# Causal attention in FP32 on one core: triangles of a long and a short group share chunks, output products in batches of eight chunks with strip-wise score matmuls between them

## The chip, the cores and the metric

The kernel runs on one core of one Trainium2 chip. Five engines matter: TensorE (PE) does matmuls and transposes, VectorE (DVE) and ScalarE (ACT) read its results from PSUM, GpSimd (POOL) masks diagonals, and SyncE (SP) issues the transfers. The metric is the device time of one execution in microseconds (us).

## What is computed

The input x has 4 sequences of 2048 tokens of width 256. It is normalised; the output is x plus an attention part and a small mixture of experts. The change touches the attention alone, which has 16 heads of width 16:

```python
q, k, val = (proj(Wq), proj(Wk), proj(Wv))
R_hat = (1.0 + jnp.exp(vv)) / (1.0 + jnp.exp(vv - wv * R))
scores = jax.nn.relu(jnp.einsum('bhqd,bhkd->bhqk', q, k)) * R_hat[None]
causal = jnp.triu(jnp.ones((n, n), dtype=bool), k=1)
scores = jnp.where(causal[None, None], -jnp.inf, scores)
attn = jax.nn.softmax(scores / np.sqrt(hd).astype(x.dtype), axis=-1)
ctx = jnp.einsum('bhqk,bhkd->bhqd', attn, val)
return ctx @ Wo + bo
```

`R` is the distance of two tokens, so the factor `R_hat` depends on the distance and the head.

## The kernel before

The program has three parts. `decay_table` writes the factors of each head to memory, `ffn_and_projections` makes the experts' output and the heads' q, k and v, and `attention`, from about 1694 us on, is where the change lies. The first two parts are the same in both kernels.

`attention` goes through 64 units `u`, one for each sequence and head; below a unit is called a head. The 2048 queries are 16 tiles of 128, in four groups `q` of four tiles (`QUAD`); tile `t = 4q + r` sees keys 0 to 128(t+1). The groups come in the order 3, 0, 2, 1. Counted in blocks of 128 queries by 128 keys, a head has 136.

A block goes through five steps:

1. Score matmuls (`score`, L862, BF16, three parts of q and k stacked in the contraction). They are made by slots of up to 1024 keys of one tile, in pieces of up to 512 keys, 24 slots a head. Two slots of PSUM are used in turn.
2. DVE (`scale`, L800) multiplies a slot by the factors, writes it to `rows` in SBUF and keeps the row's maximum; after a tile's last slot and one slot more, `less_max` (L809) takes the maximum off the whole row. POOL (L734) masks the diagonal block.
3. PE transposes (`transposed`, L877, FP32) the blocks by chunks into one of three PSUM banks. A chunk is a key block with the four tiles of a group. Near the diagonal there are fewer tiles: the last four key blocks of a group have 4, 3, 2 and 1, and the last two share a chunk. A head has 36 chunks.
4. ACT (`exponent`, L741) takes the exponential of a chunk into one of `NPROB` = 8 buffers `probs`.
5. PE makes the output products (`output`, L892, FP32). The stationary operand is v of 32 columns (16 of v, one of ones for the sum), the moving one a block of `probs`, and tile r of a group writes PSUM partitions 32r to 32r+31, called strip r here. All of a head accumulates in one bank. Each FP32 product is two matmuls in the trace, so a full chunk is eight of them.

Then ACT copies the sums out (`accumulated`, L754), PE transposes them (`folded`, L900, once a head), ACT copies that (`folded`), and DVE inverts and normalises (L813, L818). Every third head PE also transposes and projects finished contexts of the sequence before (L907, L918), and DVE adds (L827).

The order of the work on each engine is written out by tables that Python computes. PE's is: for each chunk c its transposes, then the score slots of `slots_after[c]`, then, at every fourth chunk, the output products of a batch of `BATCH` = 4 chunks, of which the last is two chunks old (`LAG_P` = 2), then fold, context and projection work. `slots_after` lets the scores run ahead of the transposes by `LEAD` = 76 blocks:

```python
while made < NS and key_blocks[made] <= t_blocks + LEAD and row_free(made - 2) < c:
    slots_after[c].append(made)
    made += 1
```

Each engine executes in order. PE waits before the first matmul of a slot until the slot two earlier is scaled (`scaled`), before a chunk's transposes for the rows (`row_done`, `diag_done`) and for the bank (`t_read`), and before a chunk's output products for its exponential (`t_read`). DVE waits for each slot's scores (`s_psum`).

Of the kernel before, what the change touches and what calls it, by code (L numbers as in the profile page):

```python
# [8 lines left out]
ACT = mybir.ActivationFunctionType  # L9

P = 128
# [8 lines left out]
G = 512  # L20
# [466 lines left out]
QUAD = 4  # L487
NQ = QT // QUAD
SLOT = 1024
CHUNK = QUAD * P  # L490
QW = 32
ROWS = 8 * HD
MASKED = -1e30
SM_SCALE = 1.0 / HD ** 0.5
TABLE = P - 1 + N
NU = B * H
NTB = 3
NPROB = 8
NTOP = 32


def attention(nc, q_parts, k_parts, v_dram, y_dram, table, wo, ident, out):

    ctx = ExitStack()
    with ctx:  # L505
# [22 lines left out]
        ACC = 4 + NTB  # L528
# [13 lines left out]
        inv_done, normed = sem("inv_done"), sem("normed")  # L542
        projected = sem("projected")

        order = [q for i in range(NQ // 2) for q in (NQ - 1 - i, i)]
        tiles, slots, chunks = [], [], []
        for u in range(NU):
            for q in order:
                for r in range(QUAD):
                    t = QUAD * q + r  # L550
                    slots += [(len(tiles), k, min(SLOT, (t + 1) * P - k)) for k in range(0, (t + 1) * P, SLOT)]
                    tiles.append((u, q, r))
# [3 lines left out]
        NS, NC = len(slots), len(chunks)  # L556
        tile_at = {uqr: n for n, uqr in enumerate(tiles)}
# [5 lines left out]
        chunk_at = {(u, q, k): c for c, (u, q, blocks) in enumerate(chunks) for k, r in blocks}  # L563
        last_of_quad = {(u, q): c for c, (u, q, blocks) in enumerate(chunks)}
# [5 lines left out]
        def row_free(s):  # L570
            n, k0, kn = slots[s]
            u, q, r = tiles[n]
            return chunk_at[u - 1, q, (k0 + kn) // P - 1] if u else -1

        freed = [max([-1] + [row_free(x) for x in range(max(0, s - 8), s)]) for s in range(NS)]

        BATCH, LAG_P, LAG_E, LAG_F = 4, 2, 1, 4
        LEAD = 76
        batch_after = {c: range(c - LAG_P - BATCH + 1, c - LAG_P + 1) for c in range(BATCH - 1 + LAG_P, NC, BATCH)}
        batch_after[NC - 1] = range(max(max(ks) for ks in batch_after.values()) + 1, NC) if NC - 1 not in batch_after else range(min(batch_after[NC - 1]), NC)  # L580
        output_at = {k: c for c, ks in batch_after.items() for k in ks}
        evac_after, fold_after, ctx_after, proj_after = {}, {}, {}, {}
        for u in range(NU):
            for half in range(2):
                c = output_at[last_of_quad[u, order[2 * half + 1]]]
                evac_after.setdefault(min(c + LAG_E, NC - 1), []).append((u, half))
            fold_after.setdefault(min(c + LAG_F, NC - 1), []).append(u)
        evacs_before = {c: sum(output_at[last_of_quad[u, order[2 * half + 1]]] < c for u in range(NU) for half in range(2)) for c in batch_after}
# [8 lines left out]
        slots_after, made = {-1: []}, 0  # L597
        while key_blocks[made] <= LEAD:
            slots_after[-1].append(made)
            made += 1  # L600
        made_at = {-1: made}
        t_blocks = 0
        for c in range(NC):
            slots_after[c] = []
            while made < NS and key_blocks[made] <= t_blocks + LEAD and row_free(made - 2) < c:
                slots_after[c].append(made)
                made += 1
            t_blocks += len(chunks[c][2])
            made_at[c] = made
        assert made == NS  # L610
        norm_before, add_after = {}, {}
# [28 lines left out]
        def bank_of(kind, i):  # L640
            return ps[:, 4 + ring_at[kind, i] % NTB, :]
# [7 lines left out]
        LOADS = 5  # L649
# [88 lines left out]
        def _(act_e):  # L738
            def read(kind, i, dst, src, func, scale=1.0):
                act_e.wait_ge(t_psum, ring_at[kind, i] + 1)  # L740
                nc.scalar.activation(dst, src, func, scale=scale).then_inc(t_read, 1)  # L741

            def exponent(c):
                m = len(chunks[c][2])
                if c >= NPROB:
                    act_e.wait_ge(pv_done, c - NPROB + 1)
                read("chunk", c, probs[c % NPROB][:, 0:m * P], bank_of("chunk", c)[:, 0:m * P], ACT.Exp, SM_SCALE)

            def accumulated(u, half):
                q0, q1 = sorted(order[2 * half:2 * half + 2])  # L750
                if u >= 2 and half == 0:
                    act_e.wait_ge(t_psum, ring_at["fold", u - 2] + 1)
                act_e.wait_ge(pv_done, max(batch_after[output_at[last_of_quad[u, order[2 * half + 1]]]]) + 1)
# [94 lines left out]
        def _(pe):  # L848
            mm = nc.tensor.matmul
            pe.wait_ge(consts, 2)  # L850

            def score(s, i):
                n, k0, kn = slots[s]
                u, q, r = tiles[n]
                t, k = QUAD * q + r, k0 + i * G
                wd = min(G, kn - i * G)
                if i == 0:
                    if s == first_slot[u]:
                        pe.wait_ge(qk_in[u % 2], 16 * LOADS * (u // 2 + 1))
                    if s >= 2:  # L860
                        pe.wait_ge(scaled, s - 1)
                ins = mm(ps[:, 2 * (s % 2) + i, 0:wd], qx[u % 2][:, t * P:(t + 1) * P], kx[u % 2][:, k:k + wd], start=True, stop=True)  # L862
                if (i + 1) * G >= kn:
                    ins.then_inc(s_psum, 1)

            def transposed(c):
                u, q, blocks = chunks[c]
                n = tile_at[u, q, QUAD - 1]
                if blocks[0][0] == 0:
                    pe.wait_ge(row_done, n + 1)  # L870
                if blocks[-1][0] >= QUAD * q:
                    pe.wait_ge(diag_done, n + 1)
                wait_for_bank(pe, "chunk", c)
                pieces = [(s, i) for s in slots_after[c] for i in range((slots[s][2] + G - 1) // G)]
                bank = bank_of("chunk", c)
                for i, (k, r) in enumerate(blocks):
                    last = nc.tensor.transpose(bank[:, i * P:(i + 1) * P], rows[q][:, r, k * P:(k + 1) * P], ident[:])  # L877
                    if i + 1 == len(blocks):
                        last.then_inc(t_psum, 1)
                for s, i in pieces:  # L880
                    score(s, i)

            def output(c):
                u, q, blocks = chunks[c]
                if blocks[0][0] == 0:
                    if c == first_chunk[u]:
                        pe.wait_ge(vx_done, u + 1)
# [3 lines left out]
                for i, (k, r) in enumerate(blocks):  # L891
# [30 lines left out]
            for s in slots_after[-1]:  # L922
                for i in range((slots[s][2] + G - 1) // G):
                    score(s, i)
            for c in range(NC):
                transposed(c)
                for k in batch_after.get(c, ()):
# [114 lines left out]
```

## Time and profile before

| | |
|---|---|
| median of 3 runs | 4098.67 us (4098.4 to 4099.44) |
| the profiled execution | 4097.44 us |
| its span, first to last instruction | 4095.7 us |
| mean granted TensorE clock | 0.993 of full speed |
| PE busy | 3916.2 us, 96% of the span |
| DVE busy | 2800.9 us, 68% |
| ACT busy | 1690.9 us, 41% |
| POOL busy | 842.9 us, 21% |

A share of busy time is a mean over the whole span, and matmuls overlap in the trace (one of 109 ns in the stream is shown with 272 ns). How long PE needs for a group of matmuls is therefore read from the start of the group to the start of the next one, in the timeline. In the timeline "x32" counts the instructions that a row merges.

### The profile page before, as it was taken

How to read it: one execution, taken by the hardware profiler on the slowest of the kernel's cores; microseconds unless marked ns; L12 is line 12 of the kernel's file. 1: busy time of each engine (PE TensorE's matmuls, PEld its weight loads, DVE VectorE, ACT ScalarE, POOL GpSimd, SP SyncE). 2: the span in 40 equal slices, each digit the busy share in tenths (PEclk: the TensorE clock that was granted, in tenths of full speed). 3: DMA queues.
4: the chain of work that ended last, by engine and by line, in shares of the span. 5: the costliest groups of instructions: out<-in, count | busy, mean ns of one | idle time of the engine just before them, and what ended most of it. 6: DMA issues, size and time to landing. Idle time of an engine off the chain costs nothing. (4 is left out here: it accounts for less than half of the span.)

```text
span 4095.7 us, 88280 instructions
## 1 busy us (share of the span) xinstructions
PE 3916.2 (96%) x34048; PEld 2660.4 (65%) x34048; DVE 2800.9 (68%) x5593; ACT 1690.9 (41%) x3217; POOL 842.9 (21%) x1486
## 2 busy tenths in 40 slices
PE   5999999999999999699999999999999999999998
PEld 2555555555555555477777777777777777777777
DVE  3444444444444443499999988889888889888886
ACT  2222222222222221155555555555555555555554
POOL 1333333333333333011111111111111111111110
PEclk9999999999999999799999999999999999999999
DMA  3100100110100000321222212222222223222221
GB/s 97 32 31 31 31 31 31 31 31 31 31 31 31 31 26 26 118 59 52 62 63 63 60 59 71 68 66 80 61 74 70 60 70 84 62 64 64 74 70 36
DMA packets 111171, 221.11 MB, mean 54 GB/s; under 512 B 8160, under 2 KB 85472, under 8 KB 102624
## 3 DMA queue, kind: packets, MB, share of 16 engines
q1 hardware_dynamic: 106672, 210.29, 17.5%
q8 instruction: 245, 4.01, 0.4%
q10 hardware_dynamic: 4144, 5.91, 0.4%
q14 instruction: 110, 0.90, 0.1%
HBM read 165.70 MB, written 50.47 MB: 53 GB/s over the span
## 5 line engine op out<-in xcount | busy, mean ns | idle before, releaser
L741 ACT ACTIVATE probs<-ps_attn 128x512 f32<-128x512 f32 (+1 forms) x2304 | 1244.8, 573 | 1022.3 <-PE ps_attn L877 996.5
L877 PE MATMUL ps_attn<-ident,rows 128*128 128x128 f32 x8704 | 1222.6, 276 | 0.2 <-ACT probs L741 0.2
L877 PEld LDWEIGHTS ps_attn<-ident,rows 128*128 128x128 f32 x8704 | 984.0, 141 | 225.0 <-issue 90.0
L800 DVE CUSTOM_DVE_ANT_0 rows<-ps_attn,factor 128x1024 f32<-128x1024 f32 (+7 forms) x1024 | 1006.2, 983 | 170.1 <-PE ps_attn L862 164.4
L862 PE MATMUL ps_attn<-kx,qx 128*128 128x512 bf16 (+3 forms) x2560 | 714.2, 350 | 125.2 <-DVE row_max L800 94.7
L809 DVE TENSOR_SCALAR rows<-rows,row_max 128x1664 f32<-128x1664 f32 (+15 forms) x1024 | 800.2, 782 | 0.0
L734 POOL TENSOR_SCALAR_AFFINE_SELECT rows<-rows 128x128 f32<-128x128 f32 x1024 | 299.7, 293 | 2033.3 <-DVE rows L809 2033.3
L892 PE MATMUL ps_attn<-probs,vx 128*32 128x128 f32 x17408 | 677.3, 276 | 0.0
L892 PEld LDWEIGHTS ps_attn<-probs,vx 128*32 128x32 f32 x17408 | 522.5, 109 | 174.3 <-issue 173.3
L369 DVE TENSOR_TENSOR act<-ps,silu_w 128x512 f32<-128x512 f32 x256 | 175.1, 689 | 641.1 <-POOL silu_w L185 641.1
L185 POOL TENSOR_TENSOR silu_w<-silu,weightT 128x512 f32<-128x512 f32 x256 | 338.4, 1322 | 1075.6 <-ACT silu L254 1075.6
L800 DVE CUSTOM_DVE_ANT_0 rows<-ps_attn,factor,row_max 128x640 f32<-128x640 f32 (+7 forms) x512 | 416.5, 814 | 89.4 <-PE ps_attn L862 88.5
L254 ACT ACTIVATE silu<-ps 128x512 f32<-128x512 f32 x256 | 152.9, 597 | 649.3 <-PE ps L443 501.2
L862 PEld LDWEIGHTS ps_attn<-kx,qx 128*128 128x128 bf16 x2560 | 235.8, 98 | 208.4 <-DVE row_max L800 160.1
L443 PE MATMUL ps<-loraT,b_sb 128*128 128x512 f32 x512 | 261.4, 592 | 0.0
L442 PE MATMUL ps<-xnT,wg_sb 128*128 128x512 f32 x512 | 242.2, 596 | 5.5 <-DVE b_sb L359 5.5
L447 PE MATMUL ps<-loraT,b_sb 128*128 128x512 f32 x512 | 240.8, 593 | 1.2 <-DVE act L369 1.2
L442 PE MATMUL ps<-xnT,wu_sb 128*128 128x512 f32 x512 | 240.6, 592 | 0.0
L464 PE MATMUL ps<-wd_sb,both 128*128 128x256 f32 x1024 | 231.4, 379 | 0.0
L456 PE MATMUL ps<-act,a_sb 128*128 128x512 f32 x512 | 222.3, 592 | 0.0
L464 PEld LDWEIGHTS ps<-wd_sb,both 128*128 128x128 f32 x1024 | 194.6, 190 | 33.3 <-issue 7.6
L194 POOL TENSOR_TENSOR both<-act 128x512 f32<-128x512 f32 x128 | 184.0, 1443 | 27.5 <-DVE act L369 27.5
(97 smaller groups left out, 2328.5 us busy)
## 6 DMA issues: line engine op xcount, KB each, us to landing
factor<-table SPq DMA_DIRECT2D x64, 1024.0 KB, 19.2
qx<-q_parts SPq DMA_DIRECT2D x64, 384.0 KB
kx<-k_parts SPq DMA_DIRECT2D x128, 192.0 KB
q_parts<-parts SPq DMA_DIRECT2D x96, 128.0 KB
k_parts<-parts SPq DMA_DIRECT2D x96, 128.0 KB
x_sb<-x SPq DMA_DIRECT2D x16, 512.0 KB, 3.9
v_dram<-v_sb SPq DMA_DIRECT2D x16, 512.0 KB, 3.8
y_dram<-y_sb SPq DMA_DIRECT2D x16, 512.0 KB, 2.9
```

The costliest lines, as they stand in the source:

```text
L185: nc.gpsimd.tensor_tensor(silu_w[:, n % 3, :], silu[:, n % 3, :], weightT[i][:, s, :], ALU.mult).then_inc(silu_w_done, 1)
L442: mm(out, w[:, d, cols], xnT[i][:, d, :], start=(d == 0), stop=False)
L443: last = mm(out, b[:, cols], loraT[i][:, 0, a, :], start=False, stop=True)
L447: last = mm(out, b[:, cols], loraT[i][:, 1, a, :], start=False, stop=True, skip_group_check=True)
L464: mm(out, both[:, f, tile], wd_sb[:, f, :], start=(f == 0), stop=False)
L734: nc.gpsimd.affine_select(out=diag, in_=diag, compare_op=ALU.is_ge, fill=MASKED, base=0, pattern=[[-1, P]], channel_multiplier=1).then_inc ...
L741: nc.scalar.activation(dst, src, func, scale=scale).then_inc(t_read, 1)
L800: nc.vector.tensor_tensor_reduce(out=rows[q][:, r, k0:k0 + kn], in0=ps[:, 2 * (s % 2):2 * (s % 2) + 2, :].rearrange("p a b -> p (a b)")[:, ...
L809: nc.vector.tensor_scalar(row, row, 0.0, top[:, s % NTOP:s % NTOP + 1], ALU.max, ALU.subtract).then_inc(row_done, 1)
L862: ins = mm(ps[:, 2 * (s % 2) + i, 0:wd], qx[u % 2][:, t * P:(t + 1) * P], kx[u % 2][:, k:k + wd], start=True, stop=True)
L877: last = nc.tensor.transpose(bank[:, i * P:(i + 1) * P], rows[q][:, r, k * P:(k + 1) * P], ident[:])
L892: last = mm(ps[r * QW:(r + 1) * QW, ACC, q * P:(q + 1) * P], vx[u % 2][:, k, :], probs[c % NPROB][:, i * P:(i + 1) * P], start=(k == 0), s ...
```

## The change

- Chunks. Groups are taken in pairs (3, 0) and (2, 1). Each group has its chunks of four full blocks, `QUAD * q + 1` of them. The three diagonal key blocks that are left, with 3, 2 and 1 tiles, are filled up from the other group of the pair: 3 blocks of one and 1 of the other, 2 and 2, 1 and 3. Every chunk has four blocks, and a head has 34 chunks. Groups 0 and 1 use the strips in reverse order (`strip`), so that the four blocks of a chunk lie in four strips. `folded` on ACT turns the order back, in two copies for one.
- Batches. `BATCH` is 8 for 4 and `NPROB` 12 for 8.
- Scores. Within a batch, after every second chunk, slots may be made too (`slots_between`). There each piece is done in four matmuls of 32 queries, each to its strip of PSUM (`strips=QUAD`).
- The rule that places slots: `LEAD` is 84, and the progress that it is held against is 0.625 of the transposed blocks and 0.375 of the blocks whose output products are done.

```diff
-NPROB = 8
+NPROB = 12
...
+        pairs = [(NQ - 1 - i, i) for i in range(NH)]
+        strip = lambda q, r: r if q >= NH else QUAD - 1 - r
...
-                t0 = QUAD * q
-                blocks = [[(k, r) for r in range(QUAD) if k <= t0 + r] for k in range(t0 + QUAD)]
-                chunks += [(u, q, b) for b in blocks[:-2] + [blocks[-2] + blocks[-1]]]
...
+                    chunks += [(u, half, [(q, r, k) for r in range(QUAD)]) for k in range(QUAD * q + 1)]
+                chunks += [(u, half, [(q, r, QUAD * q + i) for q, i in zip(pair, (i, QUAD - i)) for r in range(i, QUAD)]) for i in range(1, QUAD)]
...
-        BATCH, LAG_P, LAG_E, LAG_F = 4, 2, 1, 4
-        LEAD = 76
+        BATCH, LAG_P, LAG_E, LAG_F = 8, 2, 1, 4
+        LEAD, T_SHARE = 84, 0.625
...
+        def next_slots(c, progress):
+            nonlocal made
+            first = made
+            while made < NS and (key_blocks[made] <= progress + LEAD or c == NC - 1) and (made < 2 or row_free(made - 2) <= c):
+                made += 1
+            return range(first, made)
...
         for c in range(NC):
...
+            slots_after[c] = next_slots(c, QUAD * (T_SHARE * (c + 1) + (1 - T_SHARE) * outputs))
+            for k in batch_after.get(c, ()):
+                outputs += 1
+                if k % 2 and k != batch_after[c][-1]:
+                    slots_between[k] = next_slots(c, QUAD * (T_SHARE * (c + 1) + (1 - T_SHARE) * outputs))
...
-                read("fold", u, o_t[u % 2][:].rearrange("p t c -> p (t c)"), bank_of("fold", u), ACT.Copy)
+                act_e.wait_ge(t_psum, ring_at["fold", u] + 1)
+                o, bank = o_t[u % 2][:].rearrange("p (q r) c -> p q r c", r=QUAD), bank_of("fold", u).rearrange("p (q r c) -> p q r c", r=QUAD, c=QW)
+                nc.scalar.activation(o[:, 0:NH], bank[:, 0:NH, ::-1, :], ACT.Copy)
+                nc.scalar.activation(o[:, NH:NQ], bank[:, NH:NQ], ACT.Copy).then_inc(t_read, 1)
...
+            def scores(s, strips=1):
...
+                if s >= 2:
+                    pe.wait_ge(scaled, s - 1)
+                w = P // strips
+                for i, k in enumerate(range(k0, k0 + kn, G)):
+                    wd = min(G, k0 + kn - k)
+                    for a in range(0, P, w):
+                        at = (QUAD * q + r) * P + a
+                        last = mm(ps[a:a + w, 2 * (s % 2) + i, 0:wd], qx[u % 2][:, at:at + w], kx[u % 2][:, k:k + wd], start=True, stop=True)
+                last.then_inc(s_psum, 1)
...
-                for i, (k, r) in enumerate(blocks):
-                    last = mm(ps[r * QW:(r + 1) * QW, ACC, q * P:(q + 1) * P], vx[u % 2][:, k, :], probs[c % NPROB][:, i * P:(i + 1) * P],
-                              start=(k == 0), stop=(k == QUAD * q + r))
+                for q, r, k in blocks:
+                    a = strip(q, r)
+                    last = mm(ps[a * QW:(a + 1) * QW, ACC, q * P:(q + 1) * P], vx[u % 2][:, k, :], probs[c % NPROB][:, a * P:(a + 1) * P],
+                              start=(k == 0 and q >= NH), stop=(k == QUAD * q + r), skip_group_check=(q < NH))
...
             for c in range(NC):
                 transposed(c)
+                for s in slots_after[c]:
+                    scores(s)
                 for k in batch_after.get(c, ()):
                     output(k)
+                    for s in slots_between.get(k, ()):
+                        scores(s, strips=QUAD)
```

The order of the instructions on PE, in the middle of the attention of the kernel before. L877 are transposes, L862 scores (keys in the last number), L892 output products, of which the order counts each once:

```order
L877 MATMUL ps_attn<-ident,rows 128x128 x8
L862 MATMUL ps_attn<-kx,qx 128x512 x2
L877 MATMUL ps_attn<-ident,rows 128x128 x4
L892 MATMUL ps_attn<-probs,vx 32x128 x14
L877 MATMUL ps_attn<-ident,rows 128x128 x4
L862 MATMUL ps_attn<-kx,qx 128x512
L862 MATMUL ps_attn<-kx,qx 128x256
L877 MATMUL ps_attn<-ident,rows 128x128 x4
L862 MATMUL ps_attn<-kx,qx 128x512 x2
L877 MATMUL ps_attn<-ident,rows 128x128 x8
```

Four chunks make a batch (x14 here, since two of the chunks have three blocks), and no score lies inside one.

The same engine in the changed kernel, at a like place. L886 are transposes, L872 scores, L898 output products:

```order
L886 MATMUL ps_attn<-ident,rows 128x128 x12
L872 MATMUL ps_attn<-kx,qx 128x128
L872 MATMUL ps_attn<-kx,qx 128x512 x2
L886 MATMUL ps_attn<-ident,rows 128x128 x12
L872 MATMUL ps_attn<-kx,qx 128x256
L898 MATMUL ps_attn<-probs,vx 32x128 x8
L872 MATMUL ps_attn<-kx,qx 32x512 x8
L898 MATMUL ps_attn<-probs,vx 32x128 x24
L886 MATMUL ps_attn<-ident,rows 128x128 x4
L872 MATMUL ps_attn<-kx,qx 128x384
```

Eight chunks make a batch (x8 and x24 are 32 products), and a slot of 1024 keys stands inside it as eight matmuls of 32 queries.

Counted over the whole attention: 34 chunks a head for 36, 272 batches for 576, and 397 of the 1536 slots, with 667 of their 2560 pieces, lie inside batches.

## Rows read from the trace of the kernel before

**Rows 1.** The page: span, busy time by engine, the granted clock in 40 slices.
```profile
span 4095.7 us, 88280 instructions
...
PE 3916.2 (96%) x34048; PEld 2660.4 (65%) x34048; DVE 2800.9 (68%) x5593; ACT 1690.9 (41%) x3217; POOL 842.9 (21%) x1486
...
PEclk9999999999999999799999999999999999999999
```

**Rows 2.** Stretches of the attention: width, busy us of each engine, clock, DMA share, GB/s.
```profile
core 0: us, PE busy (x) PEld busy (x) DVE busy (x) ACT busy (x) POOL busy (x), PEclk, DMA share, GB/s
2000.00:2500.00 500.00, 480.69 (x6218) 375.47 (x6217) 449.41 (x904) 278.84 (x538) 68.54 (x232) 1.00 0.21 62
...
3500.00:4000.00 500.00, 481.34 (x6140) 376.88 (x6137) 444.71 (x893) 274.42 (x529) 67.39 (x228) 1.00 0.24 68
```

**Rows 3.** The waits, 1700 to 4080 us: who for whom, total us, times, longest.
```profile
ACT probs L741 <- PE ps_attn L877: 996.5, 922, 41.4
DVE rows L800 <- PE ps_attn L862: 223.5, 380, 1.3
...
PE ps_attn L862 <- DVE row_max L800: 93.1, 183, 2.0
ACT o_t L741 <- PE ps_attn L900: 69.5, 64, 1.1
```

**Rows 4.** PE's timeline at 3023 us: start, length, line, shape, count.
```profile
3023.30 0.59 PE L862 MATMUL ps_attn<-kx,qx 128*128 128x512 bf16 x2
3023.74 0.93 PE L877 MATMUL ps_attn<-ident,rows 128*128 128x128 f32 x7
3024.50 0.59 PE L862 MATMUL ps_attn<-kx,qx 128*128 128x512 bf16 x2
3025.02 1.08 PE L892 MATMUL ps_attn<-probs,vx 128*32 128x128 f32 x30
3026.04 1.09 PE L877 MATMUL ps_attn<-ident,rows 128*128 128x128 f32 x8
3026.97 0.22 PE L862 MATMUL ps_attn<-kx,qx 128*128 128x128 bf16 x1
```

**Rows 5.** PE's timeline: a batch of 28 and what follows it.
```profile
3017.22 1.29 PE L892 MATMUL ps_attn<-probs,vx 128*32 128x128 f32 x28
3018.44 0.66 PE L877 MATMUL ps_attn<-ident,rows 128*128 128x128 f32 x4
```

**Rows 6.** PE's timeline: the folds of the first head and of the 63rd.
```profile
1753.01 0.66 PE L900 MATMUL ps_attn<-ident,o_parts 128*128 128x128 f32 x4
...
4042.65 0.66 PE L900 MATMUL ps_attn<-ident,o_parts 128*128 128x128 f32 x4
```

**Rows 7.** Timeline, first 0.25 us of a batch: weight loads and matmuls of the strips.
```profile
3005.70 0.27 PEld L892 LDWEIGHTS ps_attn<-probs,vx 128*32 128x32 f32 x12 [0.26 <-issue]
3005.70 0.42 PE L892 MATMUL ps_attn<-probs,vx 128*32 128x128 f32 x8
```

**Rows 8.** The page's groups of ACT and of the output products' weight loads.
```profile
L741 ACT ACTIVATE probs<-ps_attn 128x512 f32<-128x512 f32 (+1 forms) x2304 | 1244.8, 573 | 1022.3 <-PE ps_attn L877 996.5
...
L892 PEld LDWEIGHTS ps_attn<-probs,vx 128*32 128x32 f32 x17408 | 522.5, 109 | 174.3 <-issue 173.3
```

**Rows 9.** DVE's timeline at 3029 us and 3005 us.
```profile
3004.01 1.22 DVE L800 CUSTOM_DVE_ANT_0 rows<-ps_attn,factor 128x1024 f32<-128x1024 f32 x1 [0.82 <-PE ps_attn L862]
...
3005.16 0.95 DVE L809 TENSOR_SCALAR rows<-rows,row_max 128x1408 f32<-128x1408 f32 x1
3006.03 0.74 DVE L800 CUSTOM_DVE_ANT_0 rows<-ps_attn,factor,row_max 128x512 f32<-128x512 f32 x1
...
3029.17 0.28 DVE L809 TENSOR_SCALAR rows<-rows,row_max 128x128 f32<-128x128 f32 x1
3029.37 0.55 DVE L800 CUSTOM_DVE_ANT_0 rows<-ps_attn,factor 128x384 f32<-128x384 f32 x1
...
3029.84 0.35 DVE L809 TENSOR_SCALAR rows<-rows,row_max 128x256 f32<-128x256 f32 x1
```

More of the change, by code:

```diff
@@ L543, in attention @@
         projected = sem("projected")
-        order = [q for i in range(NQ // 2) for q in (NQ - 1 - i, i)]
+        NH = NQ // 2
+        pairs = [(NQ - 1 - i, i) for i in range(NH)]
+        strip = lambda q, r: r if q >= NH else QUAD - 1 - r
         tiles, slots, chunks = [], [], []
         for u in range(NU):
[L548 to L552, printed above, removed]
-                t0 = QUAD * q
-                blocks = [[(k, r) for r in range(QUAD) if k <= t0 + r] for k in range(t0 + QUAD)]
-                chunks += [(u, q, b) for b in blocks[:-2] + [blocks[-2] + blocks[-1]]]
+            for half, pair in enumerate(pairs):
+                for q in pair:
+                    for r in range(QUAD):
+                        t = QUAD * q + r
+                        slots += [(len(tiles), k, min(SLOT, (t + 1) * P - k)) for k in range(0, (t + 1) * P, SLOT)]
+                        tiles.append((u, q, r))
+                    chunks += [(u, half, [(q, r, k) for r in range(QUAD)]) for k in range(QUAD * q + 1)]
+                chunks += [(u, half, [(q, r, QUAD * q + i) for q, i in zip(pair, (i, QUAD - i)) for r in range(i, QUAD)]) for i in range(1, QUAD)]
         NS, NC = len(slots), len(chunks)
+        assert all(sorted(strip(q, r) for q, r, k in blocks) == list(range(QUAD)) for u, half, blocks in chunks)
         tile_at = {uqr: n for n, uqr in enumerate(tiles)}
@@ L562, in attention @@
         last_chunk = [c - 1 for c in first_chunk[1:] + [NC]]
-        chunk_at = {(u, q, k): c for c, (u, q, blocks) in enumerate(chunks) for k, r in blocks}
-        last_of_quad = {(u, q): c for c, (u, q, blocks) in enumerate(chunks)}
+        chunk_at = {(u, *block): c for c, (u, half, blocks) in enumerate(chunks) for block in blocks}
+        last_of_half = {(u, half): c for c, (u, half, blocks) in enumerate(chunks)}
         ends_tile = lambda s: s + 1 == NS or slots[s + 1][0] != slots[s][0]
@@ L572, in row_free @@
             u, q, r = tiles[n]
-            return chunk_at[u - 1, q, (k0 + kn) // P - 1] if u else -1
+            return max(chunk_at[u - 1, q, r, k] for k in range(k0 // P, (k0 + kn) // P)) if u else -1
         freed = [max([-1] + [row_free(x) for x in range(max(0, s - 8), s)]) for s in range(NS)]
-        BATCH, LAG_P, LAG_E, LAG_F = 4, 2, 1, 4
-        LEAD = 76
+        BATCH, LAG_P, LAG_E, LAG_F = 8, 2, 1, 4
+        LEAD, T_SHARE = 84, 0.625
         batch_after = {c: range(c - LAG_P - BATCH + 1, c - LAG_P + 1) for c in range(BATCH - 1 + LAG_P, NC, BATCH)}
@@ L584, in attention @@
             for half in range(2):
-                c = output_at[last_of_quad[u, order[2 * half + 1]]]
+                c = output_at[last_of_half[u, half]]
                 evac_after.setdefault(min(c + LAG_E, NC - 1), []).append((u, half))
             fold_after.setdefault(min(c + LAG_F, NC - 1), []).append(u)
-        evacs_before = {c: sum(output_at[last_of_quad[u, order[2 * half + 1]]] < c for u in range(NU) for half in range(2)) for c in batch_after}
+        evacs_before = {c: sum(output_at[last_of_half[u, half]] < c for u in range(NU) for half in range(2)) for c in batch_after}
         for b in range(B):
@@ L595, in attention @@
                     proj_after.setdefault(min(c + 19 + 8 * half, NC - 1), []).append((b, g, half))
[L597 to L602, printed above, removed]
-        for c in range(NC):
[L604 to L608, printed above, removed]
+        made, made_at = 0, {}
+        def next_slots(c, progress):
[4 more added lines that the diff above has]
+            return range(first, made)
+        slots_first, slots_after, slots_between = next_slots(-1, 0), {}, {}
+        outputs = 0
+        for c in range(NC):
+            slots_after[c] = next_slots(c, QUAD * (T_SHARE * (c + 1) + (1 - T_SHARE) * outputs))
[3 more added lines that the diff above has]
+                    slots_between[k] = next_slots(c, QUAD * (T_SHARE * (c + 1) + (1 - T_SHARE) * outputs))
             made_at[c] = made
@@ L743, in exponent @@
             def exponent(c):
-                m = len(chunks[c][2])
                 if c >= NPROB:
                     act_e.wait_ge(pv_done, c - NPROB + 1)
-                read("chunk", c, probs[c % NPROB][:, 0:m * P], bank_of("chunk", c)[:, 0:m * P], ACT.Exp, SM_SCALE)
+                read("chunk", c, probs[c % NPROB][:], bank_of("chunk", c), ACT.Exp, SM_SCALE)
             def accumulated(u, half):
-                q0, q1 = sorted(order[2 * half:2 * half + 2])
+                q1, q0 = pairs[half]
                 if u >= 2 and half == 0:
                     act_e.wait_ge(t_psum, ring_at["fold", u - 2] + 1)
-                act_e.wait_ge(pv_done, max(batch_after[output_at[last_of_quad[u, order[2 * half + 1]]]]) + 1)
+                act_e.wait_ge(pv_done, max(batch_after[output_at[last_of_half[u, half]]]) + 1)
                 nc.scalar.activation(o_parts[u % 2][:, q0:q1 + 1:q1 - q0, :], ps[:, ACC, :].rearrange("p (q c) -> p q c", c=P)[:, q0:q1 + 1:q1 - q0, :],
@@ L850, in _ @@
             pe.wait_ge(consts, 2)
-            def score(s, i):
+            def scores(s, strips=1):
                 n, k0, kn = slots[s]
                 u, q, r = tiles[n]
[L855 to L864, printed above, removed]
@@ L866, in transposed @@
-            def transposed(c):
[L867 to L872, printed above, removed]
-                wait_for_bank(pe, "chunk", c)
-                pieces = [(s, i) for s in slots_after[c] for i in range((slots[s][2] + G - 1) // G)]
-                bank = bank_of("chunk", c)
-                for i, (k, r) in enumerate(blocks):
[L877 to L881, printed above, removed]
+                if s == first_slot[u]:
+                    pe.wait_ge(qk_in[u % 2], 16 * LOADS * (u // 2 + 1))
@@ new lines, in transposed @@
+            def transposed(c):
+                u, half, blocks = chunks[c]
+                for q in sorted({q for q, r, k in blocks}):
+                    n = tile_at[u, q, QUAD - 1]
+                    if blocks[0][2] == 0:
+                        pe.wait_ge(row_done, n + 1)
+                    if blocks[-1][2] >= QUAD * q:
+                        pe.wait_ge(diag_done, n + 1)
+                wait_for_bank(pe, "chunk", c)
+                for q, r, k in blocks:
+                    at = strip(q, r) * P
+                    last = nc.tensor.transpose(bank_of("chunk", c)[:, at:at + P], rows[q][:, r, k * P:(k + 1) * P], ident[:])
+                last.then_inc(t_psum, 1)
@@ L883, in output @@
             def output(c):
[L884 to L887, printed above, removed]
+                u, half, blocks = chunks[c]
+                if c == first_chunk[u]:
+                    pe.wait_ge(vx_done, u + 1)
                 if c == min(batch_after[output_at[c]]) and evacs_before[output_at[c]]:
@@ L890, in output @@
                 pe.wait_ge(t_read, read_count["chunk", c])
-                for i, (k, r) in enumerate(blocks):
-                    last = mm(ps[r * QW:(r + 1) * QW, ACC, q * P:(q + 1) * P], vx[u % 2][:, k, :], probs[c % NPROB][:, i * P:(i + 1) * P],
-                              start=(k == 0), stop=(k == QUAD * q + r))
+                for q, r, k in blocks:
+                    a = strip(q, r)
+                    last = mm(ps[a * QW:(a + 1) * QW, ACC, q * P:(q + 1) * P], vx[u % 2][:, k, :], probs[c % NPROB][:, a * P:(a + 1) * P],
+                              start=(k == 0 and q >= NH), stop=(k == QUAD * q + r), skip_group_check=(q < NH))
                 last.then_inc(pv_done, 1)
@@ L920, in project @@
                 last.then_inc(t_psum, 1)
-            for s in slots_after[-1]:
-                for i in range((slots[s][2] + G - 1) // G):
-                    score(s, i)
+            for s in slots_first:
+                scores(s)
             for c in range(NC):
                 transposed(c)
+                for s in slots_after[c]:
+                    scores(s)
                 for k in batch_after.get(c, ()):
                     output(k)
+                    for s in slots_between.get(k, ()):
+                        scores(s, strips=QUAD)
                 if c == NC - 1:
```

## The prediction

> **What bounds the kernel now.** I begin with the page. PE is busy 96% of the span, and its clock is near full in all slices but one [rows 1]. Over the attention the stretches show PE at 481 of each 500 us with the granted clock at 1.00, DVE at 445 to 449, and ACT at 274 to 279 [rows 2]. So PE sets the pace and DVE stands closely behind it; both have to be priced. ACT, POOL and the DMA (a quarter busy) have room. Then the waits: ACT waits 996.5 us for transposes and DVE 223.5 us for scores, while PE waits only 93.1 us, all of it for DVE to empty a score slot [rows 3]. PE's busy share hides what its time goes into, so the third view is its timeline. There one reads the step from the start of a group to the start of the next.
>
> Seven transposes take 3024.50 − 3023.74 = 0.76 us, 0.109 each; a slot of 1024 keys takes 0.44 [rows 4]. From the slot at 3024.50 to the first output product are 0.52 us, 0.08 to 0.09 more than the slot needs. The batch of 30 products behind it, which is eight steps of four strips (8 × 0.109 = 0.87), takes 1.02, 0.15 more. The eight transposes after it take 0.93 for 0.87, 0.06 more. A change from full-width work to strips **and back costs 0.09 + 0.15 + 0.06, some 0.29 us**, and there are nine of them in a head. The batch of 28 takes 3018.44 − 3017.22 = 1.22 us, though it has fewer products [rows 5]: the merged chunk of 2 + 1 blocks has two products in one strip, which run one after the other, and the chunk of three leaves a strip empty. It comes to ten steps for eight.
>
> The fold comes once a head. From the first at 1753.01 to the 63rd at 4042.65 are 62 heads, **36.9 us each** [rows 6]. PE's own work in that, by the steps above: 136 transposes 14.8; 36 chunks, of which the four merged ones need four steps for two, 80 steps × 0.109 = 8.7; scores 136 blocks × 0.44/8 = 7.5; nine switches 2.6; the fold's four transposes 0.4; contexts and projections, which every fourth head has on average with eight steps of 0.109 and sixteen of 256 columns at 0.22, 1.0. That is 35.0, and 1.9 are left for waits and their after-effects; the waits view has 93.1/64 = 1.5 of them. DVE's work: a scale of 1024 takes 1.15 us and one of 384 takes 0.47, so 0.06 + 1.06 per thousand keys; `less_max` of 1408 takes 0.87 and of 128 takes 0.20, so 0.13 + 0.52 per thousand [rows 9]. With 24 slots, 16 tiles and 17408 keys a head this is 20.0 + 11.2 = 31.2 us, about 32 with inverses and adds. Its busy share gives at most 449.4/500 × 36.9 = 33.2 [rows 2].
>
> **The change, part by part.** Sums are against the profiled execution, 4097.4 us; the median of the runs is 1.2 above it.
>
> Batches of eight: 304 of 576 switches go, all on the engine that sets the pace. 304 × 0.29 = **−88 us**. It holds only if the scores inside a batch do not switch the array themselves; that is why they are done by strips.
>
> Chunks of four strips: 34 × 2 = 68 steps a head for 80. 12 × 64 × 0.109 = **−84 us**. The number of transposes and of products is unchanged. ACT loses two exponentials a head of 0.57 us [rows 8]; it waits half its time, so that is worth nothing. Waits and semaphores that went with the lost batches cost nothing apart from what the switch includes.
>
> Strip-wise scores: 667 pieces become four matmuls each. No row shows a BF16 score in strips, so it is bounded. The nearest row is the start of a batch: in 0.25 us eight product matmuls have begun, twelve weights of theirs are loaded beside them, and the length of 0.42 is that of two steps, not of eight [rows 7]; four strips run side by side. By that a piece costs what it costs now, plus at most the later start of the last strip. I take 0.02 us, 667 × 0.02 = **+13 us**. The low end is 0 (the next step in strip 0 need not wait for strip 3), the high end that the four run one after the other, three times 0.18 us for the mean piece of 430 keys, +360 us; the high end is a rival below. A gain is excluded, since the scores' columns stay the same.
>
> Weight loads of these strips: those of the products take 109 ns each for 17408 of them, 522 us beside the matmuls [rows 8], and the batch still runs at 0.109 a step, so they are hidden. I take nothing. In its section on packing small matmuls (Part 3) the Trainium skill, TensorE: Matmul & The Clock Gate, says that a weight load overlaps matmuls in flight only when the row group differs, and all strips here use the same rows. By that rule each piece would show its load, +73 us, and the sum would be 4023. Rows 7 disagree with it.
>
> Placement of the slots: in the order the scores are now spread also through the batches. This acts on the waits. A slot costs DVE 32/24 = 1.33 us on average and PE and DVE have two slots between them, so about that much unevenness is taken up; a batch of eight without scores (1.87 us) would not be. By the rows' prices PE's work falls to 35.0 − 1.4 (4.75 switches) − 1.3 (12 steps) + 0.2 = 32.5 us a head, next to DVE's 32. The work is even now, so there is less slack by which one of them catches up, while the steps between slots are more even than before. The waits may fall to half of the 1.9 us (−60 us) or grow by half (+60). I take a small growth, 0.2 us a head, **+11 us**, because DVE's slack of nearly five us a head shrinks to two.
>
> At nothing: the second copy of the fold on ACT, under 0.4 us a head in its idle time, with DVE waiting for it only a few slots later; were ACT's cover gone, 64 × 0.4 = 26 us. The `probs` buffers: ten are in use at the end of a batch of eight that lags by two, and there are 12. Three banks for runs of up to eight chunks: ACT's 0.57 against PE's 0.44 a chunk falls behind by 0.13 each, under one bank in eight, and scores lie between. Chunks that need two groups of rows wait for `row_done` of the short group too, but its slots are made many chunks earlier. A longer lead of the scores delays the first transposes by one slot, 1 us, and lengthens the tail, in which there are no scores, about as much: **+1**. SP's transfers wait for the same slots as before.
>
> Sum: 4097.4 − 88 − 84 + 13 + 11 + 1 = **3950 us**, period about 34.6 us a head. Differences under 0.2%, 8 us, can't be told from no change here.
>
> **The rivals.**
>
> DVE takes the bound with waits that grow. For it: DVE is at 89% and the period shrinks toward its 33.2 us; scores inside a batch wait for `scaled` with the products queued behind them. Against it: 31.2 us by its own steps. If PE's waits go from 1.9 to 3.1 us a head rather than 2.1, that is 64 × 1.0 more, 4014 us; 3990 to 4035.
>
> The waits shrink, since slots come at even distances: 1.9 to 0.9 us a head, 3950 − 11 − 64 = 3875; up to 3910. Against it: two engines with nearly equal work and only two slots between them.
>
> The strips of a score don't overlap: **slower**. Four matmuls read the same keys with different queries, and if the array serves them one after another, 667 pieces cost 0.54 us more each, which makes 4097 − 172 + 360 = 4285 us. It decides from 0.26 us more a piece on (172/667). Against it are the products, which do overlap, though with different moving blocks and in FP32.
>
> Each piece shows one weight load: the loads of a score stand right behind products in the same strips, and if they wait until these are through, 667 × 0.11 us [rows 8] come on top, 3950 + 73 = 4023 us. Against it is rows 7, where the next products' loads go on under the running ones. (The page named above states the rule that would do this.)
>
> The change doesn't do what it says: going between FP32 products and BF16 scores in strips drains the array as before. Then 365 places inside batches cost up to 0.29 us, +106: 4056 us.
>
> **How the numbers follow.** The forecast (3915 to 3990) gets 0.53, waits that shrink 0.14, DVE's bound 0.17, shown weight loads 0.05, drains inside batches 0.05, serial strips 0.06. The range 3900 to 4035 leaves out the serial strips, the drains and half of the smaller waits, 0.18. All but the serial strips give faster by over 8 us: 0.92; within 8 us 0.02, for a mix that cancels; slower 0.06.
>
> **What would show it.** The period from fold to fold at 34 to 35 us. In PE's timeline 32 products with a slot of 1024 keys inside take 8 × 0.22 + 0.44 + 0.15, about 2.3 us, with no step over 0.11 around the scores. A piece of 512 keys in strips takes 0.22 to 0.24 us, not 0.9. 272 steps of 0.20 us from products to transposes. DVE above 93% in the stretches, its wait for scores below 150 us, and PE's wait for `row_max` between 90 and 160. The forecast is wrong if PE's wait exceeds 200 us or a piece takes over 0.3.

## The result and the profile after

The changed kernel takes 3897.44 us (median of 4 runs, 3895.76 to 3898.02) against 4098.83 us, a ratio of 0.951 with a 95% interval from 0.949 to 0.952. That is 201 us off, where 148 were forecast, and 2.6 us below the low end of the range.

The page after, by the lines of [rows 1]:

```profile
span 3896.2 us, 91055 instructions
...
PE 3725.1 (96%) x35778; PEld 2622.8 (67%) x36049; DVE 2786.4 (72%) x5593; ACT 1642.9 (42%) x3153; POOL 845.8 (22%) x1486
```

PE's share is still 96%, and by it alone nothing has changed. A stretch of the attention after, with the columns of [rows 2], tells more:

```profile
2000.00:2500.00 500.00, 481.06 (x7218) 401.25 (x7283) 488.63 (x990) 292.86 (x572) 75.60 (x254) 1.00 0.23 68
```

DVE went from 449 to 489 of 500 us, 98% busy, and is the fuller engine now. PE stands at 481 as before, at the same granted clock, 1.00. The waits after, 1700 to 3880 us, against [rows 3]:

```profile
PE ps_attn L872 <- DVE row_max L808: 56.1, 94, 2.0
DVE rows L808 <- PE ps_attn L872: 34.1, 78, 0.9
```

DVE's wait for scores fell from 223.5 to 34.1 us, and PE's wait for DVE from 93.1 to 56.1. That DVE's wait would fall under 150 us was forecast; for PE's wait the forecast had 90 to 160 us. The same view of PE alone, from the first fold to the 63rd, before (1753 to 4043 us) and after (1758 to 3847 us):

```profile
PE ps_attn L862 <- DVE row_max L800: 86.3, 175, 0.8
```
```profile
PE ps_attn L872 <- DVE row_max L808: 48.2, 85, 0.8
```

After, 11.7 us of waits for GpSimd's masks and 2.6 us without a releaser come on top, so PE waits 62.5 us for 86.3 over the same 62 heads. Both engines wait less for each other, although DVE has less room: between these folds it is busy 2031.5 of 2088.5 us and idle for 57, where it was idle for 240 of 2289.6.

PE's timeline after, around a batch with a slot of 1024 keys inside and at two folds 62 heads apart:

```profile
1758.23 0.60 PE L906 MATMUL ps_attn<-ident,o_parts 128*128 128x128 f32 x4
...
3010.86 1.08 PE L898 MATMUL ps_attn<-probs,vx 128*32 128x128 f32 x32
3011.76 0.61 PE L872 MATMUL ps_attn<-kx,qx 128*32 128x512 bf16 x8
3012.19 1.06 PE L898 MATMUL ps_attn<-probs,vx 128*32 128x128 f32 x32
3013.18 0.55 PE L886 MATMUL ps_attn<-ident,rows 128*128 128x128 f32 x3
...
3846.72 0.49 PE L906 MATMUL ps_attn<-ident,o_parts 128*128 128x128 f32 x3
```

Eight chunks and the slot take 3013.18 − 3010.86 = 2.32 us, the 2.3 that the forecast gave. The slot in strips, eight matmuls, takes 3012.19 − 3011.76 = 0.43 us, no more than the 0.44 of two full-width matmuls in [rows 4]. The period from fold to fold is (3846.72 − 1758.23)/62 = 33.7 us for 36.9 before [rows 6], under the 34 to 35 that were expected. The timeline of both parts of PE at the slot shows that its weights are loaded in 0.23 us from 3011.65 on, while the products in front, recorded until 3011.94, still run:

```profile
3011.43 0.51 PE L898 MATMUL ps_attn<-probs,vx 128*32 128x128 f32 x12
3011.65 0.23 PEld L872 LDWEIGHTS ps_attn<-kx,qx 128*32 128x32 bf16 x8
```

### The profile page after: what moved, and what is told of

Read it like the earlier page. It is cut to its first block and busy times, and to the rows that moved or that the text cites. A ratio compares the mean times of both kernels' runs of the same rounds, so it can differ in the third digit from the quotient of the medians.

```text
span 3896.2 us, 91055 instructions
## 1 busy us (share of the span) xinstructions
PE 3725.1 (96%) x35778; PEld 2622.8 (67%) x36049; DVE 2786.4 (72%) x5593; ACT 1642.9 (42%) x3153; POOL 845.8 (22%) x1486
## 5 line engine op out<-in xcount | busy, mean ns | idle before, releaser
L747 ACT ACTIVATE probs<-ps_attn 128x512 f32<-128x512 f32 x2176 | 1184.7, 599 | 914.9 <-PE ps_attn L886 903.6
L886 PE MATMUL ps_attn<-ident,rows 128*128 128x128 f32 x8704 | 1165.3, 275 | 14.2 <-POOL rows L740 11.7
L886 PEld LDWEIGHTS ps_attn<-ident,rows 128*128 128x128 f32 x8704 | 987.0, 141 | 174.2 <-issue 59.4
L872 PE MATMUL ps_attn<-kx,qx 128*32 128x512 bf16 (+7 forms) x4290 | 665.4, 346 | 102.6 <-DVE row_max L808 57.0
L898 PE MATMUL ps_attn<-probs,vx 128*32 128x128 f32 x17408 | 596.2, 274 | 0.0
L898 PEld LDWEIGHTS ps_attn<-probs,vx 128*32 128x32 f32 x17408 | 467.4, 110 | 116.8 <-issue 70.1
L872 PEld LDWEIGHTS ps_attn<-kx,qx 128*32 128x32 bf16 (+1 forms) x4561 | 249.8, 97 | 158.1 <-DVE row_max L808 112.3
```

Of the source, the lines that this page charges most:

```text
L872: last = mm(ps[a:a + w, 2 * (s % 2) + i, 0:wd], qx[u % 2][:, at:at + w], kx[u % 2][:, k:k + wd], start=True, stop=True)
L886: last = nc.tensor.transpose(bank_of("chunk", c)[:, at:at + P], rows[q][:, r, k * P:(k + 1) * P], ident[:])
L898: last = mm(ps[a * QW:(a + 1) * QW, ACC, q * P:(q + 1) * P], vx[u % 2][:, k, :], probs[c % NPROB][:, a * P:(a + 1) * P], start=(k == 0 and ...
```

## Experiments: the parts of the change

**The shared chunks without the rest** (`pairs_batch4`). The edit is shown against the changed kernel; `NPROB` is 8 too. The rule that places slots stays that of the changed kernel in one point: it counts the chunk being transposed, so a slot stands one chunk earlier than in the kernel before with the same lead.

```diff
-        BATCH, LAG_P, LAG_E, LAG_F = 8, 2, 1, 4
-        LEAD, T_SHARE = 84, 0.625
+        BATCH, LAG_P, LAG_E, LAG_F = 4, 2, 1, 4
+        LEAD, T_SHARE = 76, 1.0
...
-                if k % 2 and k != batch_after[c][-1]:
+                if False:
```

> The shared chunks alone: four strips in every chunk, batches of four, eight probs buffers, lead 76 blocks counted by transposes, no scores inside batches; against the kernel before. If the steps of the output products on TensorE are what it saves: 12 steps x 64 heads x 0.109 us = 84 us and, with 544 batches for 576, 32 x 0.29 = 9 us more, so 4004 us. If VectorE's pace or the waits take it back, above 4040.

3970.9 us, 0.969 [0.967, 0.971]: 128 us off, 35 more than the 93 that steps and switches account for. The rule accounts for the surplus: `before_rule` below is the kernel before with this one point of the rule and takes 4050.4 us. Against it the shared chunks bring 80 us for the 93 priced.

**Batches of eight alone** (`before_batch8`): `BATCH` 8 and `NPROB` 12 in the kernel before.

> Batches of eight alone, with twelve probs buffers, on the kernel before. The switches saved are 288 x 0.29 = 84 us, so 4015 us if nothing else moves. If a batch of 2 us without scores starves VectorE and this comes back on the path, 4030 to 4070, with VectorE's wait for scores above 220 us and TensorE's wait for row_max above 93 us.

4117.2 us, 1.004 [1.003, 1.006]: 0.4% slower, although 288 switches are gone. The time is 102 us over what the switches alone would give. From 1760 to 3840 us PE's wait for DVE is 109 us for 79 before, DVE's for scores 232 for 199. The clock has a part in it too. Its mean over the profiled run is 0.988 for 0.993 before, 0.5% of 4122 us, so by an estimate up to 20 of the 102 us come from stretches in which PE ran at the lower of its two levels, 1.2 GHz. In one such stretch (2930 to 2942 us, granted clock 0.86) PE had first waited 0.77 us for DVE, and the batch behind took 3.4 us where the next one, at 1.00, took 2.1. No other lead was tried with these batches.

**No slots inside batches** (`no_between`): `if False:` as above, in the changed kernel, nothing else.

> The changed kernel with no scores inside batches (all slots full-width, after the transposes). TensorE's work is the same, since a strip-wise piece costs what a full-width one does. If only TensorE's work counts, 3897 us. If VectorE sets the pace and needs evenly spaced slots, its idle time grows by some 0.5 us in each of 272 batches or less: 3940 to 4020 us.

4119.7 us, 222 us over the changed kernel with the same matmul work, beyond the expected range, and 0.5% slower than the kernel before. The mean granted clock is 0.991 for 0.993, by an estimate 8 of the 222 us. The waits (1760 to 3840 us), and one batch in the timelines of PE and DVE:

```profile
DVE rows L808 <- PE ps_attn L872: 220.8, 201, 2.4
PE ps_attn L872 <- DVE row_max L808: 173.9, 270, 1.9
```
```profile
3000.48 1.95 PE L898 MATMUL ps_attn<-probs,vx 128*32 128x128 f32 x64
3002.36 0.66 PE L886 MATMUL ps_attn<-ident,rows 128*128 128x128 f32 x4
...
3005.24 0.60 PE L886 MATMUL ps_attn<-ident,rows 128*128 128x128 f32 x4 [1.43 <-POOL rows L740]
```
```profile
3000.72 1.27 DVE L808 CUSTOM_DVE_ANT_0 rows<-ps_attn,factor,row_max 128x1024 f32<-128x1024 f32 x1
...
3003.11 0.29 DVE L808 CUSTOM_DVE_ANT_0 rows<-ps_attn,factor 128x128 f32<-128x128 f32 x1 [1.11 <-PE ps_attn L872]
3003.33 1.28 DVE L817 TENSOR_SCALAR rows<-rows,row_max 128x2048 f32<-128x2048 f32 x1
```

During the 1.88 us of the batch DVE uses up its slot, and it stands still for 1.11 us until scores come behind the next transposes. Then PE comes with three slots at once, waits 0.29 us for DVE in its turn, and waits 1.43 us more for GpSimd's mask of a row. That mask follows the `less_max` of 2048 keys, which DVE could begin only at 3003.33.

**The same, with the slots spread evenly along the transposes** (`pairs_batch8`): `LEAD, T_SHARE = 76, 1.0` besides.

> The shared chunks with batches of eight, no scores inside them, lead 76 blocks counted by transposes alone: differs from pairs_batch4 (3971 us) by the batches and buffers only, and from no_between (4120 us) in that the slots lie evenly along the transposes rather than in a clump behind each batch. If a batch of 1.9 us without scores is what starves VectorE, whatever the spacing around it: 4030 to 4100 us. If it was the clump in no_between: 3971 - 272 x 0.29 = 3892, up to 3930 us.

4019.1 us, 0.981 [0.979, 0.982], between the two cases expected. So about 100 of the 222 us were the clump of slots behind each batch, and 122 are left for batches without scores, at this lead: no other was tried. Against `pairs_batch4` the 272 switches fewer should give 79 us, and it is 48 slower.

**Slots inside batches full-width** (`between_full`): `scores(s)` for `scores(s, strips=QUAD)`.

> The changed kernel with the slots inside batches made full-width (one matmul of 128 queries a piece). Each of the 365 places then switches the array twice: up to 0.29 us each, 106 us of TensorE. If TensorE had slack of that size (VectorE bound), the time rises by less, to 3920 to 3970 us; if TensorE sets the pace, to 3985 to 4005. If switching is not what strips avoid, 3897.

3958.0 us, 61 over the changed kernel and in the range expected where DVE sets the pace. PE's timeline of such a batch:

```profile
3003.38 0.64 PE L898 MATMUL ps_attn<-probs,vx 128*32 128x128 f32 x16
3003.96 0.61 PE L872 MATMUL ps_attn<-kx,qx 128*128 128x512 bf16 x2
...
3005.94 0.65 PE L886 MATMUL ps_attn<-ident,rows 128*128 128x128 f32 x4
```

From its first product to the transposes the batch with its slot takes 3005.94 − 3003.38 = 2.56 us, where the same batch of the changed kernel takes 2.32. A slot in full width inside a batch costs some 0.25 us, which strips save. 365 × 0.25 = 91 us of PE's work make 61 us of time.

## Experiments: which engine bounds the kernel

**Less work on PE** (`pe_light`). The kernel leaves out the output products of ten of a head's 34 chunks, and its results are not those of the reference. The softmax scale is smaller too.

```diff
             def output(c):
...
+                skipped = lambda c: c % 2 == 0 and all(0 < k < QUAD * q + r for q, r, k in chunks[c][2])
+                if skipped(c):
+                    return
...
-                last.then_inc(pv_done, 1)
+                last.then_inc(pv_done, 2 if c and skipped(c - 1) else 1)
```

> The changed kernel with the output products of ten of a head's 34 chunks left out (even chunks without a first or a diagonal block) and the softmax scale made small, so that no row's sum is zero. TensorE loses 10 x 64 x 0.218 = 140 us of work. If VectorE sets the pace, the time falls by no more than its idle 57 us: 3845 to 3885 us. If TensorE sets it, it falls to 3760.

3864.1 us: 140 us of work off PE give 33 us, and PE's wait for DVE (1760 to 3840 us) goes from 48 to 125 us. DVE sets the pace in the changed kernel.

**Less work on DVE**, in both kernels (`dve_light_after`, `dve_light_before`): `row = rows[q][:, r, 0:(k0 + kn) // 2]` in `less_max`, `SM_SCALE = 1e-4 / HD ** 0.5`. The maximum is left on the second half of each row.

> The changed kernel with the maximum taken off only the first half of each row (softmax scale made small), which takes 8704 x 0.52 ns = 4.5 us a head, 290 us in all, off VectorE. If VectorE sets the pace in the changed kernel, the time falls until TensorE's own work bounds it: TensorE's waits are 100 to 150 us, so 3760 to 3810 us. If TensorE sets the pace, 3870 or more.

> The same half rows on the kernel before. Here TensorE sets the pace, so that only its waits for row_max can go, 93 us by the waits view and 1.9 x 64 = 122 us by the sum: 3980 to 4050 us.

3835.3 us and 4017.3 us. 290 us of work off DVE give 62 us in the changed kernel, less than expected, and 82 in the kernel before, as expected. So **DVE's work makes PE wait for at least 62 us in the changed kernel and at least 82 us before**, each with its own placing of slots. The two times are upper bounds of what PE needs, not its floors. In `dve_light_before` PE still waits for DVE (1760 to 3840 us; in `dve_light_after` it is 4.3 us):

```profile
PE ps_attn L862 <- DVE row_max L800: 24.0, 117, 0.3
```

And `before_lead84` below does the whole work of both engines in 4009.5 us, 8 us under the 4017.3. For DVE an estimate is 3897 less its 57 idle us, 3840 us; `pe_light` came to 3864. By these numbers each engine alone would need some 60 us less than the changed kernel takes, and what lies between is waiting of one for the other.

**`less_max` of the shortest group on GpSimd** (`pool_q0`). DVE leaves these rows out, and PE and GpSimd wait accordingly; the part of the edit that does the work:

```diff
+                if by_pool(n):
+                    s = last_slot_of[n]
+                    pool.wait_ge(scaled, s + 1)
+                    row = rows[q][:, r, 0:(t + 1) * P]
+                    nc.gpsimd.tensor_scalar(row, row, 0.0, top[:, s % NTOP:s % NTOP + 1], ALU.max, ALU.subtract).then_inc(pool_row, 1)
```

> The changed kernel with less_max of the shortest group (widths 128 to 512) on GpSimd, which is 78% idle. VectorE loses 4 x 0.13 + 1280 x 0.00052 = 1.2 us a head, 76 us in all. If VectorE sets the pace, the time falls by 30 to 70 us: 3830 to 3870. If TensorE does, 3890 or more; if GpSimd and VectorE hinder each other in SBUF, above 3897.

3889.7 us, 8 off, where 30 to 70 were expected of a kernel that DVE paces. DVE's wait for scores went from 33 to 81 us (1760 to 3840 us), so it hands most of what it gained back as waiting. Why is open: PE's own work can't be the limit, since `dve_light_after` does it in 3835 us. A small part is that DVE itself got slower beside GpSimd: `less_max` of 1152 keys takes 1013 ns on average for 817 (45 of them each, 2000 to 3500 us), some 12 us in 62 heads, while a `scale` of 1024 stays at 1220 ns for 1222.

## Experiments: the placing of slots

> The kernel before with one thing of the new placing rule: the progress counts the blocks of the chunk being transposed, and a slot may stand behind the chunk that frees its rows. pairs_batch4 came out 33 us under the steps and switches that it saves. If the rule made that, about 4065 us here; if the even chunks did, 4090 to 4105.

4050.4 us, 0.989 [0.987, 0.990] (`before_rule`). The edit moves `t_blocks += len(chunks[c][2])` ahead of the loop that places slots, and takes `<= c` for `< c`. 48 us come from slots that stand one chunk earlier.

> The kernel before with the lead of the scores raised from 76 to 80 blocks, nothing else. It gives nearly the same order as before_rule. If the lead made that run's gain: 4045 to 4056 us. If something else of the rule did: 4098.

4052.2 us with a lead of 80 and nothing else (`before_lead80`), within 2 us of the rule. It is the lead.

> The kernel before with a lead of 84, as in the changed kernel. If more lead means fewer waits: 4050 or less, down to 4020, the floor that dve_light_before showed. If it is where the slots fall against the batches: anywhere from 4040 to 4110, with no order between 76, 80 and 84.

4009.5 us, 0.978 [0.977, 0.980]: **one number in the kernel before is worth 90 us**, more than the expectation allowed with its floor of 4020. DVE's waits before a `scale` (1760 to 3840 us):

```profile
DVE rows L800 <- PE ps_attn L862: 65.1, 258, 0.5
DVE rows L800 <- remote: 40.9, 58, 1.0
```

DVE's wait for scores was 199 us in that window with 76, and its longest falls from 1.3 to 0.5 us. A wait of up to 1.0 us comes in once a head, whose releaser the profile doesn't name, so 106 us are left of 199. PE's waits in the view fell from 79 to 34 us, by half of the 90 us gained. The view counts a wait only from the end of the matmul before it, and a matmul with a step of 109 ns is recorded with 272, so the short waits don't appear in it.

> The changed kernel with the lead of the kernel before. If the amount of lead took the waits away: 3930 to 3950 us, the forecast of 3950. If the slots inside the batches did, the lead matters little: 3890 to 3905.

3899.4 us, as expected if slots inside the batches decide: the changed kernel does not care. There a lead that is off by two chunks costs 2 us, where it cost 90 in the kernel before.

> pairs_batch4 (3971 us) with a lead of 80, which this rule counts one chunk ahead, so it stands for the 84 of the kernel before. If the lead's 90 us and the shared chunks' 93 us add up, 4010 - 93 = 3917 us, and batches of eight with strips bring some 20 us; if VectorE's floor (3840) already holds it back, 3925 to 3950.

> The same with a lead of 84. If more lead is all that is needed: as pb4_lead80 or better, 3910 to 3935. If the place against the batches decides: up to 3975.

4003.1 us with a lead of 80 and 3978.0 with 84, where 76 gave 3970.9. The first is outside its range. The gains don't add up, and more lead is not better. PE's waits for DVE (1760 to 3840 us) go along: 85 and 68 us for 37. That this comes from the place of the slots against the batches is argued, not shown. The best of these four-chunk versions stays 73 us behind the changed kernel.

## Experiments: a version beyond both

> The changed kernel with batches of twelve chunks and sixteen probs buffers: 182 batches for 272, 90 x 0.29 = 26 us less work on TensorE. VectorE has only 57 us of idle time left, so by the reading that both engines are now close to their floors the gain is 0 to 20 us, 3877 to 3897; if TensorE set the pace, 3871.

> Both: batches of twelve and less_max of the shortest group on GpSimd. Each engine is relieved, VectorE by 76 us, TensorE by 26 us. If the two bound the time together, this gives more than either alone: 3860 to 3880 us. If what is left is the placing of slots, 3880 to 3897.

> Batches of twelve with less_max of the shortest group on GpSimd and a lead of 88. Against 3881 us with 84: if the lead is still short, 3865 to 3875; if the rows' buffers or the place against the batches decide, 3875 to 3900.

3887.8 us (`batch12`), 3881.2 (`batch12_pool`) and 3875.2 (`b12p_lead88`). Fewer switches take 10 of the 26 us of work that they save, and GpSimd's share another 7, the longer lead 6. `batch12_pool` lies in the range expected where what is left is the placing of slots. The last one (`BATCH` 12, `NPROB` 16, `LEAD` 88, the shortest group's `less_max` on GpSimd) lies at the edge of both its ranges and is the fastest kernel here, 0.946 [0.944, 0.947] of the time before and 22 us under the changed kernel. With both engines lighter, DVE still waits 79 us for scores and PE 42 for DVE (1760 to 3840 us).

## Why the prediction was right, and where it was not

- **The bound.** PE set the pace with DVE behind it: 290 us off DVE gave the kernel before only 82. Right. In the changed kernel DVE sets it (`pe_light`).
- **Switches, −88, and strips per chunk, −84.** The steps in the timeline are as priced: eight chunks and a slot in 2.32 us. The shared chunks, against `before_rule`, brought 80 us for 93. No run has the −88 by itself, since batches of eight with all slots outside them got slower.
- **Strip-wise scores, +13.** They cost nothing: 0.43 us for the slot. The low end of the bound was right: the product behind the slot starts 0.43 us after it, so the later start of the last strip doesn't show. The rivals of serial strips and of a drain inside batches fell with it.
- **Weight loads.** The loads of the scores lie under the products in front of them, in strips with the same rows, as [rows 7] had it. By the rule of the Trainium skill (TensorE: Matmul & The Clock Gate, Part 3) a load overlaps matmuls in flight only where the row group differs. The trace doesn't agree: eight loads take 0.23 us under running products of the same rows, and the slot takes 0.43 us.
- **Waits, +11: the step that failed.** The prediction said that they grow by 0.2 us a head, because DVE's slack shrinks. They fell. Of the 199.4 us between the profiled executions (4097.4 and 3898.0), 172 are switches and steps at their prices, and 27 are left, where the forecast had 25 in the other direction (13 + 11 + 1): together the 52 us that were missed. The period says the same. Before, 36.9 − 35.0 = 1.9 us a head were more than PE's work. After, the work is 32.3 us (the 32.5 without 0.2 for the strips) and 33.7 − 32.3 = 1.4 are left, −0.5 a head or some −32 us, for +11. The two ways differ by 5 us, which stay open. PE's waits in the view fell by 24 us. DVE's slack shrank even more than was said, from 3.9 to 0.9 us a head (240 and 57 us in 62 heads), so it was the inference from slack to waits that failed. The forecast had named the reason for the fall, slots at more even distances, and gave it 0.14 in a rival of 3875 to 3910 us, which is where the time lies.
- **How far the reason is shown.** `no_between` and `pairs_batch8` move slots with the same scores and products and cost 222 and 122 us, and in the kernel before one number moved 90. So the placing makes waits of this size. No run keeps the old rule of progress and adds slots inside the batches alone, so how much of the fall is due to each stays open.
- **What was missed in the profile before.** The waits of the kernel before were not the price of its shape. They came from where its slots fell against its batches, 90 us by the lead alone. [rows 3] had DVE's wait of 223.5 us beside PE's of 93.1: two engines that each wait for the other, with PE always the fuller, were here the sign of uneven slots. The prediction priced only the second number.
- **The engine that bounds.** The rival "DVE takes the bound" came true in its cause (`pe_light`) and not in its price: DVE at 98% busy waits hardly at all. The range's low end, 3900, cut through the other rival's 3875 to 3910, and the time lies 2.6 us under it.

## What to carry to other kernels

Where two in-order engines hand work to each other through two buffers, first see whether each waits for the other. If so, move the hand-overs against the long stretches (here by one number) before changing the stretches: that alone gave the kernel before 90 us, where the whole change gives 201. Making a stretch longer to save switches paid here only with hand-overs inside it. Batches of eight cost 19 us in the kernel before and 48 us over `pairs_batch4` with all slots outside, both at a lead of 76 alone, and with slots inside, batches of eight and twelve are the fastest versions here. Taking work off one engine shows how much the other waits for it. The time that is left is an upper bound of the other's own work, since waits can remain.

## What the runs showed of the hardware

- A BF16 matmul of 128 queries by 512 keys, split into four of 32 queries in four column strips between FP32 products in the same strips, takes 0.22 us (0.43 for two), the same as in one piece, with its weight loads hidden.
- A slot of two full-width BF16 matmuls among strip-wise FP32 products costs about 0.25 us more than the same slot in strips (`between_full`).
- GpSimd's `tensor_scalar` with two operations on FP32 in SBUF, 128 to 512 wide, takes 1.39 us on average in `pool_q0` (the profiler's lengths on GpSimd are rough), where the same on DVE is recorded with 0.28 (128 keys) to 0.48 us (512):

```profile
L747 POOL TENSOR_SCALAR rows<-rows,row_max 128x128 f32<-128x128 f32 x248 | 345.2, 1392 | 0.3
```
